# Decoder block on one Trainium2 core: matmuls without a reader placed in TensorE's waits of the prologue

## Chip, core and metric

The kernel runs on one NeuronCore of a Trainium2 chip. The metric is the device time of one execution in microseconds (us); lower is better. All engines of the core (TensorE, called PE in the profile; VectorE, DVE; ScalarE, ACT; GpSimd, POOL; SyncE, SP, which issues the DMAs) run instruction streams of their own and meet at semaphores.

## What is computed

One pre-norm decoder layer in float32 on x of 8 sequences x 128 tokens x 128 channels, with 16 heads of 8 channels. Cut to what matters:

```
x = x + attn(layernorm(x))          # qkv projection, rotary embedding, softmax, projection, bias
x = x + xattn(layernorm(x), ctx)    # queries from x, keys and values from ctx, causal mask and padding mask
x = x + moe(layernorm(x))           # 8 experts, top 2, silu(x w1) * (x w3) through w2
# attn:  out = softmax(rope(q) @ rope(k).T * d**-0.5) @ v
```

## The kernel before, in words

Attention is cut into 16 pieces n (8 sequences of self-attention, n = 0 to 7, then 8 of cross-attention) and each piece into 4 units of 4 heads; u = 4n + g is the unit's number. For one piece the flow is:

- **Preparation.** project_qk (L374) multiplies the transposed, normalised input by the rearranged weights: 4 float32 matmuls into one bank. DVE's rope (L813, L814) multiplies by the tables, POOL adds (sum_self, L1050), ACT, DVE and POOL split the result into three bfloat16 pieces (hi_self L626, rest, mid_self L631, lo, repeat_self L769), SP writes them to DRAM (write_parts, L312) and reads them back in stacked form into q_rows and k_rows (read_rows, L298, semaphore stacked[n]).
- **First scores.** scores_a(u) (L401 to L420): 4 matmuls into bank_a; unit 4n waits for stacked[n], every unit from the third on for max_done(u - 1), the maximum of the unit two before it. DVE's maximum(u) (L790) reduces the bank. After a piece's fourth maximum, split_max(n) (L798, L799) makes neg_max_h, TensorE transposes it (max_transpose, L456 to L461), ACT copies it (take_max, L653), and SP puts it into q_rows (put_shift, L318, semaphore shifted[n]).
- **Second scores and values.** scores_b(u) (L431) computes transposed scores with the shift, ACT takes exp (L720), product_v(u) (L451) multiplies by the values two units later (LAG = 2).

scores_a runs LEAD_UNITS = 9 units ahead of scores_b. So TensorE's program has a prologue written out by hand (L498 to L520): transposes and projections of sequences 0 to 5 (start_banks: bank_b0, bank_b1, bank_r0, bank_r1, bank_b0, bank_b1), the value projections (L381), then scores_a(0) to scores_a(8), with the three turn calls (transposes of ctx and of the cross weights, L396) behind units 1, 3 and 5 and max_transpose(0) behind unit 3. After that comes one loop over n and g in which the same order repeats: scores_a(u + 9), scores_b(u), product_v(u - 2), and by g the projection matmul (L534), max_transpose(n + 1), project_qk(n + 6), transposes of results (L561, L570, L595) and the cross projections (L580 to L582). The tail of the kernel is the feed-forward part (up L479 to L481, down L493).

SP's order around the change is fixed: write_parts(3), stack_self(2), put_shift(0), write_parts(4), stack_self(3), then for n = 0: put_shift(1), stack_self(4), write_parts(5); for n = 1: put_shift(2), stack_self(5), write_parts(6). stack_self(p) waits until piece p has landed in DRAM (written[p]).

DVE begins (L914 to L917) with memsets of one_rows, of k_rows 0 and 1, and of q_rows 0, then takes the statistics of sequence 0 when x has arrived. q_zero[0] tells SP that q_rows 0 is cleared. const_h tells that ident_h and causal_h (bfloat16 identity and causal mask, L933, L934) are written.

The loop behind the prologue, and how it starts:

```
for u in range(LEAD_UNITS):
    scores_a(u)
    if u in (1, 3, 5):
        turn(u // 2)
    if u == NU - 1:
        max_transpose(0)
```

Of the kernel before, what the change touches and what calls it, by code (L numbers as in the profile page):

```python
# [48 lines left out]
U32 = mybir.dt.uint32  # L49

P = 128
# [3 lines left out]
GH = 4  # L55
NU = NH // GH
# [12 lines left out]
HB = NB // 2  # L69
# [17 lines left out]
def decoder_block(nc, x, ctx_in, mask, w_qkv, w_proj, b_proj, wq, wk, wv, wo, w_gate, w1, w3, w2, const, out):  # L87
    with ExitStack() as stack:
        def sb(name, shape, dt):
            return stack.enter_context(nc.sbuf_tensor(name, shape, dt))  # L90

        def psum(name):
            return stack.enter_context(nc.psum_tensor(name, [P, 512], F32))

        def sem(name):
            return stack.enter_context(nc.semaphore(name))
# [4 lines left out]
        bank_r = [psum("bank_r0"), psum("bank_r1")]  # L101
        bank_m = psum("bank_m")
# [9 lines left out]
        ident_h = sb("ident_h", [P, P], BF16)  # L112
        causal_h = sb("causal_h", [P, P], BF16)
# [39 lines left out]
        q_rows = sb("q_rows", [ROWS, NB, NH, P], BF16)  # L153
# [50 lines left out]
        const_h = sem("const_h")  # L204
        q_zero = [sem(f"q_zero{b}") for b in range(NB)]
# [9 lines left out]
        qkv_ready, rope_done, v_ready, v_taken = sem("qkv_ready"), sem("rope_done"), sem("v_ready"), sem("v_taken")  # L215
# [149 lines left out]

        @block.tensor
        def _(pe):
            def transpose_x1(group, bank):
                for i, b in enumerate(range(group.start, group.stop)):
                    pe.wait_ge(xn1_done, b + 1)  # L370
                    mm = pe.transpose(bank[:, i * P:(i + 1) * P], xn1[:, b, :], ident)
                mm.then_inc(x1T_ready, 1)

            def project_qk(p, bank):  # L374
                for i in range(4):
                    mm = pe.matmul(bank[:, i * P:(i + 1) * P], wqk[:, i, :], x1T[:, p, :], start=True, stop=True)
                mm.then_inc(qkv_ready, 1)

            def project_v(half, bank):
                for i in range(HB):  # L380
                    mm = pe.matmul(bank[:, i * P:(i + 1) * P], x1T[:, half * HB + i, :], wqkv_sb[:, 2 * P:3 * P],  # L381
                                   start=True, stop=True)
                mm.then_inc(v_ready, 1)

            def turn(i):

                if i == 0:
                    pe.wait_ge(in_ctx, 16)
                    pe.wait_ge(v_taken, 2)
                else:  # L390
                    pe.wait_ge(turned, i)
                if i == 2:
                    pe.wait_ge(in_wx, 64)
                for j in range(4):
                    src = wx_sb[:, j, :] if i == 2 else ctx_sb[:, 4 * i + j, :]
                    mm = pe.transpose(bank_m[:, j * P:(j + 1) * P], src, ident)  # L396
                mm.then_inc(turn_ready, 1)

            def scores_a(u):
                n, g = divmod(u, NU)  # L400
                b = n % NB  # L401
                if g == 0:
                    pe.wait_ge(stacked[n], 32 if n < NB else 48)
                if u == 0:
                    pe.wait_ge(k_ones, 32)
                if u < 2:

                    pe.wait_ge(*((v_taken, 1) if u else (x1T_taken, 2)))
                else:
                    pe.wait_ge(max_done, u - 1)  # L410
                bank = bank_a[u % 2]
                for j in range(GH):
                    h = g * GH + j
                    mm = pe.matmul(bank[:, j * P:(j + 1) * P], q_rows[:, b, h, :], k_rows[:, b, h, :],  # L414
                                   start=(n < NB or j == 0), stop=(n < NB), skip_group_check=True)
                if n >= NB:

                    mm = pe.matmul(bank[:, :], ident_h[:], causal_h[:].unsqueeze(1).to_broadcast([P, GH, P]),  # L418
                                   start=False, stop=True, skip_group_check=True)
                mm.then_inc(sa_ready, 1)  # L420
# [35 lines left out]
            def max_transpose(n):  # L456
                pe.wait_ge(nmh_done, n + 1)
                if n == 0:
                    pe.wait_ge(const_h, 1)
                pe.transpose(bank_n[0:2 * NH, 0:P // 2].bitcast(BF16),  # L460
                             neg_max_h[:, n % 2, :, :].rearrange("p a h -> p (a h)"), ident_h[:]).then_inc(nmT_ready, 1)  # L461
# [33 lines left out]
                mm.then_inc(down_ready, 1)  # L495


            pe.wait_ge(in_const, 16)  # L498
            transpose_x1(norm_groups[0], bank_n)
            pe.wait_ge(in_wqkv, 16)  # L500
            pe.wait_ge(w_swapped, 1)
            pe.wait_ge(x1T_taken, 1)
            project_qk(0, start_banks[0])
            transpose_x1(norm_groups[1], bank_a[0])
            pe.wait_ge(x1T_taken, 2)
            for p in range(1, HB):
                project_qk(p, start_banks[p])
            transpose_x1(norm_groups[2], bank_m)
            project_v(0, bank_a[1])
            pe.wait_ge(x1T_taken, 3)  # L510
            for p in range(HB, START):
                pe.wait_ge(rope_done, p - HB + 1)
                project_qk(p, start_banks[p])
            project_v(1, bank_m)
            for u in range(LEAD_UNITS):
                scores_a(u)
                if u in (1, 3, 5):
                    turn(u // 2)
                if u == NU - 1:
                    max_transpose(0)  # L520
            for n in range(FIRST, TAIL):
                for g in range(NU):
                    u = n * NU + g
# [6 lines left out]
                    if g == 0 and 2 <= n <= NA + 1:  # L530
                        pe.wait_ge(oT_taken, n - 1)
                        if n == 2:
                            pe.wait_ge(in_proj, 32)
                        pe.matmul(bank_m[:, 0:P], attn_oT[:], wproj_sb[:] if n - 2 < NB else wxT[:, 3, :],  # L534
                                  start=True, stop=True).then_inc(proj_ready, 1)
# [222 lines left out]
        def _(dve):  # L758
# [138 lines left out]
            def add_expert(k):  # L897
# [13 lines left out]
                        ins.then_inc(y_part, 1)  # L911
                ins.then_inc(y_taken, 1)

            dve.memset(one_rows[:].bitcast(U32), ONES)  # L914
            for b in range(2):
                dve.memset(k_rows[:, b].bitcast(U32), 0).then_inc(k_zero, 1)
            dve.memset(q_rows[:, 0].bitcast(U32), 0).then_inc(q_zero[0], 1)  # L917
            dve.wait_ge(in_x[0], 16)
            norm_stats(res[:, 0, :], 0)
            dve.wait_ge(in_const, 16)  # L920
# [59 lines left out]
            for n in range(FIRST, TAIL):  # L980
                for g in range(NU):
                    u = n * NU + g
# [197 lines left out]
```

## Time and profile before

| what | value |
|---|---|
| time before, median of 3 runs | 216.1 us (215.72, 216.1, 218.29) |
| the profiled execution, its own time | 215.54 us |
| its span in the trace | 213.5 us |
| PE busy | 190.3 us, 89% of the span |
| DVE, ACT, POOL busy | 149.0, 108.9, 91.6 us |
| mean granted clock of TensorE | 0.967 of full |

The span is shorter than the execution's time by 2.04 us, which lie around it. Times in rows are us from the start of the span. "PEclk" or the granted clock is TensorE's clock as a share of full speed (2.4 GHz); 0.50 is 1.2 GHz. Rows of the timeline merge neighbouring instructions of one line and give start, duration, engine, line, operation, output and inputs, count, and in brackets the idle time ahead of the group and what ended it. A float32 matmul appears as two instructions, a bfloat16 one as one. The duration of one matmul holds its latency as well; groups that follow each other closely start at a shorter distance than they last.

### The profile page before, as it was taken

The numbers are of one execution on the slowest core, as the hardware profiler recorded it, in microseconds if no ns is written. First come the engines' busy times: TensorE is split into PE (matmuls) and PEld (weight loads), VectorE is DVE, ScalarE is ACT, GpSimd is POOL, SyncE is SP. The second block draws the span as 40 slices with busy tenths as digits, with TensorE's granted clock in tenths as the row PEclk, the third lists the DMA queues.
The fourth block names the chain that finished last, engine by engine and source line by source line (L and its number), as shares of the span: only waits on it lengthen the run. The fifth ranks groups of instructions, "written<-read, shape, count | busy, mean of one in ns | idle before, by whom it ended". The sixth has DMA issues, their size and how long they took to land.

```text
span 213.5 us, 5092 instructions
## 1 busy us (share of the span) xinstructions
PE 190.3 (89%) x1812; PEld 147.0 (69%) x1812; DVE 149.0 (70%) x442; ACT 108.9 (51%) x232; POOL 91.6 (43%) x144
## 2 busy tenths in 40 slices
PE   0688459977999999999999979899999999999993
PEld 0487348755766677767666646588888888888883
DVE  7588765775887777888898875876656555545554
ACT  8576644746677667676647666522237322232320
POOL 7253241556222112765656666454333444333300
PEclk9999965899999999999999997999999999999999
DMA  4926786454446676445634463000000001000001
GB/s 114 242 55 142 161 191 145 95 119 111 112 95 130 141 149 147 107 110 111 140 92 149 152 191 108 2 0 5 0 0 0 3 0 49 0 3 0 0 0 49
DMA packets 32833, 18.25 MB, mean 85 GB/s; under 512 B 22738, under 2 KB 31130, under 8 KB 32810
## 3 DMA queue, kind: packets, MB, share of 16 engines
q1 hardware_dynamic: 32810, 17.95, 35.8%
q8 instruction: 14, 0.23, 0.4%
q14 instruction: 9, 0.07, 0.1%
HBM read 11.35 MB, written 5.77 MB: 80 GB/s over the span
## 4 chain that ended last, share of the span: by engine, by line
PE 58%; DVE 12%; POOL 3%; issue 3%; ACT 1%; DVEq 0%; ACTq 0%
PE bank_r L493 13%; PE bank_r L451 5%; PE bank_a L414 4%; PE bank_b L431 4%; PE bank_b L479 3%; PE bank_b L481 3%; PE bank_b L480 3%; PE bank_a L479 3%; PE bank_a L480 3%; PE bank_a L481 3%; PE bank_m L561 3%; DVE neg_max L790 3%; PE bank_m L534 2%; PE bank_a L418 2%; DVE xn L780 2%
## 5 line engine op out<-in xcount | busy, mean ns | idle before, releaser
L790 DVE TENSOR_REDUCE neg_max<-bank_a 128x4 f32<-128x512 f32 x64 | 43.1, 678 | 4.3 <-PE bank_a L414 4.2
L720 ACT ACTIVATE probs<-bank_b 128x512 f32<-128x512 f32 x64 | 37.8, 599 | 11.6 <-PE bank_b L431 11.6
L493 PEld LDWEIGHTS bank_r<-w_sb,hid 128*128 128x128 f32 x256 | 30.7, 192 | 1.2
L493 PE MATMUL bank_r<-w_sb,hid 128*128 128x128 f32 x256 | 31.1, 275 | 0.0
L414 PE MATMUL bank_a<-k_rows,q_rows 96*128 96x128 bf16 x256 | 26.1, 230 | 4.0 <-DMA k_rows<-scratch 3.3
L664 ACT ACTIVATE silu_sb<-bank_a 128x512 f32<-128x512 f32 x16 | 9.6, 598 | 35.1 <-PE bank_a L481 35.0
L451 PE MATMUL bank_r<-probs,v_aug 128*9 128x128 f32 x512 | 26.8, 283 | 0.0
L431 PE MATMUL bank_b<-q_rows,k_rows 96*128 96x128 bf16 x256 | 26.2, 227 | 0.0
L1106 POOL TENSOR_SCALAR_AFFINE_SELECT probs<-probs 128x512 f32<-128x512 f32 x32 | 20.6, 653 | 12.1 <-ACT probs L720 11.9
L414 PEld LDWEIGHTS bank_a<-k_rows,q_rows 96*128 96x128 bf16 x256 | 17.5, 103 | 10.1 <-DMA k_rows<-scratch 3.9
L431 PEld LDWEIGHTS bank_b<-q_rows,k_rows 96*128 96x128 bf16 x256 | 19.8, 102 | 4.7 <-issue 0.6
L907 DVE SCALAR_TENSOR_TENSOR res<-bank_r,gates,res 128x128 f32<-128x128 f32 x64 | 18.0, 344 | 6.2 <-PE bank_r L493 6.2
L1076 POOL TENSOR_SCALAR w_hi<-w_sb 128x512 fp32r<-128x512 f32 x14 | 8.7, 620 | 31.2 <-PE bank_b L481 31.2
L895 DVE TENSOR_TENSOR hid<-bank_a,silu_sb 128x512 f32<-128x512 f32 x16 | 11.0, 689 | 11.9 <-ACT silu_sb L664 11.9
L1078 POOL TENSOR_TENSOR w_lo<-w_sb,w_hi 128x512 fp32r<-128x512 f32 x14 | 18.0, 1284 | 1.2
L895 DVE TENSOR_TENSOR hid<-bank_b,silu_sb 128x512 f32<-128x512 f32 x16 | 11.1, 691 | 10.5 <-ACT silu_sb L664 10.5
L1040 POOL TENSOR_SCALAR veps<-mv 128x1 f32<-128x1 f32 (+2 forms) x19 | 3.7, 193 | 33.6 <-DVE mv L777 33.4
L780 DVE TENSOR_SCALAR xn<-res,mv,rstd 128x128 f32<-128x128 f32 x24 | 9.7, 419 | 9.4 <-POOL rstd L1042 9.3
L664 ACT ACTIVATE silu_sb<-bank_b 128x512 f32<-128x512 f32 x16 | 9.6, 598 | 13.1 <-PE bank_b L481 13.1
L715 ACT ACTIVATE r_sb<-bank_r 128x512 f32<-128x512 f32 x16 | 9.6, 597 | 12.3 <-PE bank_r L451 12.3
L479 PE MATMUL bank_a<-x_hi,w_lo 128*128 128x512 f32 x32 | 13.9, 435 | 0.0
L479 PE MATMUL bank_b<-x_hi,w_lo 128*128 128x512 f32 x32 | 12.9, 404 | 0.0
(138 smaller groups left out, 381.7 us busy)
## 6 DMA issues: line engine op xcount, KB each, us to landing
q_rows<-scratch SPq DMA_DIRECT2D x16, 192.0 KB, 3.6
k_rows<-scratch SPq DMA_DIRECT2D x16, 192.0 KB, 3.9
w_sb<-in_L_ffn_w_dram SPq DMA_DIRECT2D x12, 256.0 KB, 3.5
scratch<-parts SPq DMA_DIRECT2D x8, 320.0 KB, 3.1
scratch<-parts_x SPq DMA_DIRECT2D x8, 320.0 KB, 3.6
q_rows<-fresh_rows SPq DMA_DIRECT2D x8, 72.0 KB
ctx_sb<-in_ctx_dram SPq DMA_DIRECT2D x1, 512.0 KB, 4.7
res<-in_x_dram SPq DMA_DIRECT2D x1, 256.0 KB, 3.9
```

The lines of the kernel that those rows point to most:

```text
L414: mm = pe.matmul(bank[:, j * P:(j + 1) * P], q_rows[:, b, h, :], k_rows[:, b, h, :], start=(n < NB or j == 0), stop=(n < NB), skip_group_c ...
L431: mm = pe.matmul(bank_b[u % 2][:, j * P:(j + 1) * P], k_rows[:, b, h, :], q_rows[:, b, h, :], start=True, stop=True)
L451: mm = pe.matmul(bank_r[n % 2][32 * j:32 * j + DH + 1, g * P:(g + 1) * P], v_aug[:, n % NB, g * GH + j, :], probs[:, u % PR, j * P:(j + 1) ...
L479: pe.matmul(bank[:, :], w_lo[:, k % 2, a, cs], x_hi[:, hs, :].rearrange("p b t -> p (b t)"), start=True, stop=False)
L493: mm = pe.matmul(bank_r[k % 2][:, bb * P:(bb + 1) * P], hid[:, k % 2, c, bb * P:(bb + 1) * P], w2_sb[:, k % NE, c, :], start=(c == 0), sto ...
L664: act.activation(silu_sb[:, c, :], up_banks[c][0][:, :], ACT.Silu).then_inc(silu_done, 1)
L720: act.activation(probs[:, u % PR, :], bank_b[u % 2][:, :], ACT.Exp, scale=SCALE)\
L790: dve.tensor_reduce(neg_max[:, n % 2, g * GH:(g + 1) * GH], bank_a[u % 2][:, :].rearrange("p (h k) -> p h k", h=GH), AX.X, ALU.max, negate ...
L895: dve.tensor_tensor(hid[:, k % 2, c, :], up_banks[c][1][:, :], silu_sb[:, c, :], ALU.mult).then_inc(hid_done, 1)
L907: ins = dve.scalar_tensor_tensor(out=res[:, b, :], in0=bank_r[k % 2][:, bb * P:(bb + 1) * P], scalar=gates[:, b, e:e + 1], in1=res[:, b, : ...
L1078: pool.tensor_tensor(w_lo[:, k % 2], w13_sb[:, e], w_hi[:, k % 2].bitcast(F32), ALU.subtract).then_inc(w_split, 1)
L1106: pool.affine_select(out=probs[:, u % PR, :], in_=probs[:, u % PR, :], compare_op=ALU.is_ge, fill=0.0, base=0, pattern=[[0, GH], [1, P]], ...
```

## The change

TensorE gets a helper keep_warm(count, bank, left, right) that issues count matmuls of 512 columns (bfloat16) into a bank that is overwritten later without being read. It is called:

- 9 times 512 columns at the very start, from the cleared q_rows 0, into bank_m, behind a wait on q_zero[0];
- 2 ahead of scores_a(0), from ident_h and causal_h into bank_r[1], behind waits on const_h and on rope_done of 4 (bank_r[1] is read by rope(3));
- 5 between turn(1) and max_transpose(0), 2 behind max_transpose(0), and 6 behind scores_a(7), all into bank_r[1].

DVE clears q_rows 0 first, ahead of one_rows and k_rows, where it had cleared it last. Nothing is removed.

```
             def keep_warm(count, bank, left, right):
                 for _ in range(count):
                     pe.matmul(bank[:, :], left, right, start=True, stop=True, skip_group_check=True)
...
+            pe.wait_ge(q_zero[0], 1)
+            keep_warm(9, bank_m, q_rows[:, 0, 0, :], q_rows[:, 0, 0:GH, :])
             pe.wait_ge(in_const, 16)
             transpose_x1(norm_groups[0], bank_n)
...
             project_v(1, bank_m)
+            pe.wait_ge(const_h, 1)
+            pe.wait_ge(rope_done, HB)
+            keep_warm(2, bank_r[1], ident_h[:], causal_h[:].unsqueeze(1).to_broadcast([P, GH, P]))
             for u in range(LEAD_UNITS):
                 scores_a(u)
                 if u in (1, 3, 5):
                     turn(u // 2)
                 if u == NU - 1:
+                    keep_warm(5, bank_r[1], ident_h[:], causal_h[:].unsqueeze(1).to_broadcast([P, GH, P]))
                     max_transpose(0)
+                    keep_warm(2, bank_r[1], ident_h[:], causal_h[:].unsqueeze(1).to_broadcast([P, GH, P]))
+                if u == 2 * NU - 1:
+                    keep_warm(6, bank_r[1], ident_h[:], causal_h[:].unsqueeze(1).to_broadcast([P, GH, P]))
...
+            dve.memset(q_rows[:, 0].bitcast(U32), 0).then_inc(q_zero[0], 1)
             dve.memset(one_rows[:].bitcast(U32), ONES)
             for b in range(2):
                 dve.memset(k_rows[:, b].bitcast(U32), 0).then_inc(k_zero, 1)
-            dve.memset(q_rows[:, 0].bitcast(U32), 0).then_inc(q_zero[0], 1)
             dve.wait_ge(in_x[0], 16)
```

## Rows read from the trace of the kernel before

**Rows 1.** The page, part 2: granted clock in 40 slices, tenths of full speed.
```profile
PEclk9999965899999999999999997999999999999999
```
**Rows 2.** Busy time by stretch: length, busy us (count) by engine, PEclk, DMA.
```profile
28.84:39.01 10.17, 8.35 (x69) 6.48 (x70) 6.59 (x16) 3.74 (x10) 2.67 (x4) 0.50 0.77 156
...
127.76:131.20 3.44, 3.44 (x30) 2.15 (x31) 1.50 (x7) 1.81 (x4) 2.37 (x6) 0.50 0.60 195
```
**Rows 3.** One line, L376 on PE, in three stretches: duration ns min/median/max.
```profile
L376 PE MATMUL bank_b<-x1T,wqk x8: 421/421/553, 7.3 to 8.9; 128*128 128x128 f32 x8
...
L376 PE MATMUL bank_b<-x1T,wqk x16: 275/275/377, 17.8 to 19.6; 128*128 128x128 f32 x16
...
L376 PE MATMUL bank_n<-x1T,wqk x8: 421/421/582, 35.2 to 36.9; 128*128 128x128 f32 x8
```
**Rows 4.** Timeline of PE, 6 to 32 us: the waits that the change fills.
```profile
6.39 0.45 PE L371 MATMUL bank_n<-consts,xn 128*128 128x128 f32 x1 [6.39 <-DVE xn L780]
...
21.69 0.62 PE L414 MATMUL bank_a<-k_rows,q_rows 96*128 96x128 bf16 x8 [0.90 <-DMA k_rows<-scratch]
...
26.21 0.23 PE L460 MATMUL bank_n<-ident_h,neg_max_h 128*32 128x128 bf16 x1 [1.77 <-DVE neg_max_h L799]
27.17 0.62 PE L414 MATMUL bank_a<-k_rows,q_rows 96*128 96x128 bf16 x8 [0.73 <-DMA k_rows<-scratch]
...
31.27 1.03 PE L414 MATMUL bank_a<-k_rows,q_rows 96*128 96x128 bf16 x8 [1.71 <-DMA k_rows<-scratch]
```
**Rows 5.** Waits of DVE from 9 to 21.7 us, the longest: total, times, longest.
```profile
DVE xn L780 <- POOL rstd L1042: 0.9, 1, 0.9
```
**Rows 6.** Timeline of PE: a 512-column bfloat16 matmul and the next start.
```profile
68.94 0.38 PE L418 MATMUL bank_a<-causal_h,ident_h 128*128 128x512 bf16 x1
69.16 0.39 PE L431 MATMUL bank_b<-q_rows,k_rows 96*128 96x128 bf16 x4
```
**Rows 7.** Timeline of PE, 33 to 46.3 us: at the granted 0.50, and behind it.
```profile
33.28 0.63 PE L431 MATMUL bank_b<-q_rows,k_rows 96*128 96x128 bf16 x4
33.71 0.63 PE L414 MATMUL bank_a<-k_rows,q_rows 96*128 96x128 bf16 x4
...
35.24 2.08 PE L376 MATMUL bank_n<-x1T,wqk 128*128 128x128 f32 x8
37.11 0.63 PE L414 MATMUL bank_a<-k_rows,q_rows 96*128 96x128 bf16 x4
...
39.59 0.22 PE L460 MATMUL bank_n<-ident_h,neg_max_h 128*32 128x128 bf16 x1
39.74 0.40 PE L414 MATMUL bank_a<-k_rows,q_rows 96*128 96x128 bf16 x4
...
40.63 0.40 PE L414 MATMUL bank_a<-k_rows,q_rows 96*128 96x128 bf16 x4
...
42.95 0.39 PE L414 MATMUL bank_a<-k_rows,q_rows 96*128 96x128 bf16 x4
...
46.21 0.49 PE L534 MATMUL bank_m<-wproj_sb,attn_oT 128*128 128x128 f32 x2 [1.28 <-ACT attn_oT L748]
```
**Rows 8.** Timeline of DVE, start of the span: the memset of q_rows 0.
```profile
3.48 0.91 DVE L917 MEMSET q_rows<- 96x1024 uint32 x1 [0.16 <-issue]
```
**Rows 9.** One line, L298 on SP: k_rows 3, then 4, with both reads' landing.
```profile
L298 SPq DMA_DIRECT2D k_rows<-scratch x1: 704/704/704, 30.7 to 30.7; - x1
...
DMA to landing us min/median/max: 4.6/4.7/4.8
...
L298 SPq DMA_DIRECT2D k_rows<-scratch x1: 585/585/585, 35.2 to 35.2; - x1
...
DMA to landing us min/median/max: 3.5/3.7/3.8
```
**Rows 10.** Timeline of DVE: maximum(12) and the end of the split behind it.
```profile
38.03 0.68 DVE L790 TENSOR_REDUCE neg_max<-bank_a 128x4 f32<-128x512 f32 x1
...
38.98 0.18 DVE L799 TENSOR_TENSOR neg_max_h<-neg_max,neg_max_h 128x16 bf16<-128x16 f32 x1
```

More of the change, by code:

```diff
@@ L495, in down @@
                 mm.then_inc(down_ready, 1)
+            pe.wait_ge(q_zero[0], 1)
+            keep_warm(9, bank_m, q_rows[:, 0, 0, :], q_rows[:, 0, 0:GH, :])
             pe.wait_ge(in_const, 16)
@@ L514, in _ @@
             project_v(1, bank_m)
+            pe.wait_ge(const_h, 1)
+            pe.wait_ge(rope_done, HB)
+            keep_warm(2, bank_r[1], ident_h[:], causal_h[:].unsqueeze(1).to_broadcast([P, GH, P]))
             for u in range(LEAD_UNITS):
@@ L519, in _ @@
                 if u == NU - 1:
+                    keep_warm(5, bank_r[1], ident_h[:], causal_h[:].unsqueeze(1).to_broadcast([P, GH, P]))
                     max_transpose(0)
+                    keep_warm(2, bank_r[1], ident_h[:], causal_h[:].unsqueeze(1).to_broadcast([P, GH, P]))
+                if u == 2 * NU - 1:
+                    keep_warm(6, bank_r[1], ident_h[:], causal_h[:].unsqueeze(1).to_broadcast([P, GH, P]))
             for n in range(FIRST, TAIL):
@@ L912, in add_expert @@
                 ins.then_inc(y_taken, 1)
+            dve.memset(q_rows[:, 0].bitcast(U32), 0).then_inc(q_zero[0], 1)
             dve.memset(one_rows[:].bitcast(U32), ONES)
@@ L916, in _ @@
                 dve.memset(k_rows[:, b].bitcast(U32), 0).then_inc(k_zero, 1)
-            dve.memset(q_rows[:, 0].bitcast(U32), 0).then_inc(q_zero[0], 1)
             dve.wait_ge(in_x[0], 16)
```

## The prediction

> **What bounds the kernel now.** I read the page's clock line first. It is full almost everywhere, with a dip in slices 6 to 8 and a small one in slice 25 of 40 [rows 1]. A table of busy time by stretch places them: from 28.84 to 39.01 us the granted clock is 0.50 (1.2 GHz), and again from 127.76 to 131.20 us [rows 2]. In the second, PE is busy in all 3.44 us; in the first it is busy for 8.35 of 10.17 us, and the PE timeline shows one wait in it, 1.71 us ahead of scores_a(8) at 31.27 us [rows 4]. So from 31.27 us to 39.01 us TensorE works without a pause at half clock. Over the whole span PE is busy 89%, more than any other engine, so behind the prologue PE is what the loop waits for.
>
> The clock line hides one thing. It prints full clock for the start as well, but the same projection matmul (L376) takes 421 ns at 7.3 us, 421 ns at 35.2 us where 0.50 is granted, and 275 ns at 17.8 us [rows 3]. So the work near 7.3 us runs at the low level too, though the column says otherwise. What PE did before the recorded fall: it waited 0.90 us ahead of 21.69, 1.77 us ahead of 26.21, 0.73 us ahead of 27.17 [rows 4]. The change puts its matmuls into these waits.
>
> **Price of a fill matmul.** The nearest row is the causal one, 512 columns of bfloat16 from the same two tiles: the next group starts 0.22 us after it at full clock [rows 6]. At half clock no such row exists; four score matmuls of 128 columns there are 0.43 us apart (33.28 to 33.71) [rows 7]. So a fill costs 0.22 us at full and 0.43 us at half clock.
>
> **The nine at the start.** DVE's memset of q_rows 0 takes 0.91 us [rows 8]. Moved from last to first it starts where DVE starts, near 0.9 us, so PE may go at about 1.9 us. I take the half-clock price: 9 x 0.43 = 3.9 us, end near 5.8 us. The first real matmul waits for DVE's xn until 6.39 us [rows 4]; 0.6 us remain. At the full price they end near 3.9 us. Cost nothing; if the fill ended 0.5 us late, the first projection would be late by as much. DVE's memsets are the same four in another order, their sum ends at the same time, and SP's wait for cleared k_rows has other memsets and const_h behind it, so the move costs nothing.
>
> What do they gain? At best TensorE is at full clock from about 7 us and the projections up to 15 us take two thirds or half as long. But from 9 to 21.7 us none of DVE's waits names PE: the longest is for POOL's rstd, 0.9 us [rows 5], and the two others, shorter, are for ACT. The path to scores_a(0) goes through rope, split, write to DRAM and read back, and PE waits 0.90 us for that read [rows 4]. So a faster PE only waits longer. I count zero. The ends: no loss beyond those 0.5 us, and at most 0.9 us of gain, that longest DVE wait, if a PE result is hidden ahead of it.
>
> **The two ahead of scores_a(0).** 2 x 0.22 = 0.44 us inside 0.90 us of idle time: hidden. Their added waits are on const_h, set by DVE well before, and on rope(3). Behind them on PE stands scores_a(0), which needs stacked[0], written after rope(3) is long issued. Zero; at half clock 0.86 us still fits, just.
>
> **The five and two around max_transpose(0).** PE goes idle at 26.21 - 1.77 = 24.44 us. Five end at 24.44 + 1.1 = 25.5 us, before neg_max_h, for which the transpose starts at 26.21. Two more fit into the 0.73 us ahead of 27.17 (0.44 us). Hidden [rows 4, 6]. **The six behind scores_a(7).** PE goes idle at 31.27 - 1.71 = 29.56 us; 29.56 + 6 x 0.22 = 30.9 us, ahead of the landing at 31.27. Hidden. So at full clock all fills are free.
>
> **What they buy.** In the stretch from 24.44 to 31.27 us PE idled for 1.77 + 0.73 + 0.20 + 1.71 = 4.4 us, and the fills put 13 x 0.22 = 2.9 us of work there (the 0.20 is a wait between units that also stands earlier). I take it that this keeps the clock at 2.4 GHz throughout. Then what follows 31.27 us is worked out as a queue, since halving PE's 7.74 us (3.9 us saved) is only the upper end:
>
> - scores_a(8) starts at 31.27 in both; it waits for a DMA that no step of the change moves.
> - Units 8 to 11 now go at the pace of DVE's maxima, 0.68 us each at most; product_v(0) and the projection of sequence 6 follow. The projection took 2.08 us at half clock [rows 7] and takes about 1.0 at full. PE is ready for scores_a(12) at about 34.9 us instead of 37.11.
> - scores_a(12) needs stacked[3]. Its second read was issued at 30.7 us and landed after 4.8 us [rows 9], so at 35.5 us. SP issued it behind the write of piece 4, none of which waits for PE's speed. So scores_a(12) starts at 35.5 instead of 37.11: 1.6 us gained, and the DMA is late next.
> - From there two units of 0.89 us each (39.74 to 40.63 at full clock) [rows 7] bring PE to max_transpose(2) at 35.5 + 1.78 = 37.3 us. DVE's side: maximum(12) starts a group's own 0.40 us after scores_a(12) [rows 7], at 35.9, and the split ends 38.98 + 0.18 - 38.03 = 1.13 us after the start of that maximum [rows 10], at 37.05. PE decides: 37.3 against 39.59 us [rows 7], rounded for overlap in the first unit to 37.2. Gain 2.4 us.
> - From 39.59 us on, the clock before was full too, so all keeps its distance. Does a transfer catch it? Piece 4's read was issued at 35.2 us and landed after 3.8 us, at 39.0 [rows 9]; it stands behind the write of the same piece and not behind PE. scores_a(16), at 42.95 before [rows 7], comes at 40.6, so 1.6 us remain. From piece 5 on the reads are issued behind put_shift, which PE's transposes let go, so they come earlier with PE. None binds. The wait of 1.28 us ahead of 46.21 [rows 7] is for ACT, DVE and POOL work that itself follows from PE's results, so it moves along. After that PE bounds the loop and the 2.4 us arrive at the end.
>
> The sum: 0 + 0 + 0 - 2.4 us against the profiled execution's own 215.54 us (span 213.5 plus 2.04 around it) gives 213.1 us. That execution lies 0.56 us below the median of 216.1; the same gain from the median gives 213.7. I take 213.4 us. About 2% is what a measurement of this kernel can tell from no change, 4.3 us here; the forecast lies within it.
>
> One rule of the Trainium skill would make it smaller. Its page "TensorE: Matmul & The Clock Gate", section "Part 1: The HAM clock gate", says that for modelling the ramp penalty is under 1% of a typical kernel's span; by it at most 2.1 us of 213.5 could be had. The trace here does not agree by itself: the recorded half-clock stretches are 10.17 and 3.44 us long [rows 2].
>
> **The rivals.**
>
> (A) The fill does not hold the clock, or only delays its fall by some microseconds. For it: PE was busy at full clock with short waits before the second fall as well, where the change puts nothing, and from 25.5 to 26.2 us it still idles. Against: the worst hole, 1.77 us, shrinks to 0.7. Then part of the 2.4 us stays lost; with half of it, 215.54 - 1.2 = 214.3 us; with none 215.5 to 216.1. I put the case at 215.3 us. Chance 0.16.
>
> (B) More than forecast. stacked[3] landed after 4.8 us, but the next read of this kind after 3.8 [rows 9]; at that the gain is 3.4 us. The later half-clock stretch, 3.44 us with PE always busy, costs up to 1.7 us; the kernel now arrives there at another moment and may miss it: 2.4 + 1.7 = 4.1, with both 5.1 us, that is 210.4 to 211.4 us. For it: the fall there follows waits of PE whose place moves. Against: the waits remain, so it can as well come twice. Chance 0.12.
>
> (C) The gain is absorbed behind the prologue, at the 1.28 us wait ahead of 46.21 us or at the work of ACT and POOL there. For it: PE waits for ACT, not the other way round [rows 7]. Against: its input comes from PE's projection of sequence 7. If POOL starts no earlier, the gain is 0 to 1 us: 215.2 us. Chance 0.06.
>
> (D) Slower: the fills run at half clock and push the real work. Place: PE's program order ahead of scores_a(8). If the clock is low there, six fills cost 2.6 us and end at 29.56 + 2.6 = 32.2 us, 0.9 late for the 31.27; five ahead of max_transpose(0) end at 26.6, 0.4 late. It decides as soon as a fill costs more than 1.71 / 6 = 0.29 us. The half-clock stretch stays as well. 216.1 + 0.9 + 0.4 = 217.4 us. For it: full clock at 24 us was reached only some microseconds after 7.3 us. Against: with the nine early ones it comes sooner. Chance 0.07.
>
> **The numbers.** The forecast, clock held and 2.4 us gained (212.2 to 214.9), has 0.59. The range must leave out no more than 0.2: from 211.3, taking in the milder part of B, to 216.2, taking in A and C. Only B's full case lies beyond 2% faster: with some of the forecast's own spread 0.12. Slower by over 2% would be above 220.4 us, beyond D: 0.03. Within 2%: 0.85.
>
> **What would show it.** Right: the granted clock between 28 and 40 us at full; L376 near 7.3 and near 34 us at 275 ns; idle time ahead of scores_a(12) that ends with the landing of k_rows near 35.5 us; max_transpose(2) near 37.2 us; scores_a(0), max_transpose(0) and scores_a(8) where they were (21.7, 26.2, 31.3 us). Wrong in the main step: a 0.50 stretch in the prologue. Wrong in the zeros: scores_a(0) well ahead of 21.7 us. Wrong in the carry: max_transpose(2) early, but the projection matmul at 46.21 us not.

## The result, and the profile after

Over 20 executions the changed kernel takes 213.4 us in the median (211.81 to 216.72), the kernel before 215.72 us in the 20 beside it. The ratio is 0.9887, 95% interval 0.9867 to 0.9907: 2.4 us less, within 2%. The profiled execution took 213.04 us, with a span of 211.3 us against 213.5. Ratios leave out executions more than 1.5% above the fastest of the same kernel (three of the changed kernel's twenty, at 214.99, 216.25 and 216.72 us), so a median beside one can differ a little from it.

The page of the changed kernel, its PE row and the clock line, which answers to [rows 1]:

```profile
PE 195.9 (93%) x1836; PEld 148.0 (70%) x1836; DVE 148.5 (70%) x442; ACT 108.9 (52%) x232; POOL 91.3 (43%) x144
...
PEclk9999999999999999999999975999999999999999
```

The dip in slices 6 to 8 is gone. The later one is still there and has grown. Busy time by stretch of the changed kernel (columns as in [rows 2]) says by how much:

```profile
28.84:39.01 10.17, 9.23 (x121) 6.07 (x120) 7.96 (x18) 5.63 (x14) 3.99 (x5) 1.00 0.70 150
124.42:131.25 6.83, 6.83 (x53) 4.65 (x50) 4.20 (x23) 3.81 (x10) 4.17 (x8) 0.50 0.30 94
```

The stretch from 28.84 to 39.01 us is granted 1.00 instead of 0.50, and TensorE issues 121 matmuls in it instead of 69, some of the six last fills among them. At the end of attention the half clock lasts 6.83 us instead of 3.44.

PE's timeline of the changed kernel, which answers to [rows 4, 7]; L371 is the fill, L419 scores_a, L465 max_transpose, L548 the projection:

```profile
2.04 4.02 PE L371 MATMUL bank_m<-q_rows 96*128 96x512 bf16 x9 [2.04 <-DVE q_rows L928]
6.44 0.45 PE L376 MATMUL bank_n<-consts,xn 128*128 128x128 f32 x1 [0.38 <-DVE xn L794]
...
21.12 0.62 PE L419 MATMUL bank_a<-k_rows,q_rows 96*128 96x128 bf16 x8 [0.52 <-DMA k_rows<-scratch]
...
23.58 1.24 PE L371 MATMUL bank_r<-causal_h,ident_h 128*128 128x512 bf16 x5
25.64 0.23 PE L465 MATMUL bank_n<-ident_h,neg_max_h 128*32 128x128 bf16 x1 [0.82 <-DVE neg_max_h L813]
25.80 0.61 PE L371 MATMUL bank_r<-causal_h,ident_h 128*128 128x512 bf16 x2
26.63 0.62 PE L419 MATMUL bank_a<-k_rows,q_rows 96*128 96x128 bf16 x8 [0.22 <-DMA k_rows<-scratch]
...
28.65 1.46 PE L371 MATMUL bank_r<-causal_h,ident_h 128*128 128x512 bf16 x6
30.72 0.62 PE L419 MATMUL bank_a<-k_rows,q_rows 96*128 96x128 bf16 x8 [0.61 <-DMA k_rows<-scratch]
...
34.53 0.40 PE L419 MATMUL bank_a<-k_rows,q_rows 96*128 96x128 bf16 x4
...
36.53 0.22 PE L465 MATMUL bank_n<-ident_h,neg_max_h 128*32 128x128 bf16 x1
...
43.15 0.49 PE L548 MATMUL bank_m<-wproj_sb,attn_oT 128*128 128x128 f32 x2 [1.27 <-ACT attn_oT L762]
```

The reader is to see three things. In this profile every fill ends before the wait it stands in would have ended: each group behind one still waits for DVE or a DMA, 0.22 to 0.82 us. max_transpose(2) starts at 36.53 us instead of 39.59, 3.06 us earlier, and the projection at 43.15 instead of 46.21, again 3.06. And scores_a(0), which was to stay where it was, starts at 21.12 instead of 21.69, 0.57 us earlier. So of the 3.06 us, 2.49 come between scores_a(0) and max_transpose(2), and 0.57 before. The first matmul of down (L493 before, L498 now), behind the last attention work, starts at 139.22 us instead of 141.42, and 2.2 us are also left at the end, in the span: across the longer half clock near 125 us about 0.9 went back.

### The profile page after: what moved, and what is told of

It reads as the page before. It is cut to its first block, busy times and chain, and to the rows that moved or that the text cites. A ratio compares the mean times of both kernels' runs of the same rounds, so it can differ in the third digit from the quotient of the medians.

```text
span 211.3 us, 5141 instructions
## 1 busy us (share of the span) xinstructions
PE 195.9 (93%) x1836; PEld 148.0 (70%) x1836; DVE 148.5 (70%) x442; ACT 108.9 (52%) x232; POOL 91.3 (43%) x144
## 4 chain that ended last, share of the span: by engine, by line
PE 61%; DVE 11%; POOL 3%; issue 3%; ACT 1%; DVEq 0%; ACTq 0%
PE bank_r L498 14%; PE bank_r L456 6%; PE bank_b L436 4%; PE bank_a L419 4%; PE bank_b L484 4%; PE bank_b L486 4%; PE bank_b L485 4%; PE bank_a L485 3%; PE bank_a L484 3%; PE bank_a L486 3%; PE bank_m L575 3%; DVE neg_max L804 3%; PE bank_m L548 2%; PE bank_a L423 2%; PE bank_n L594 2%
## 5 line engine op out<-in xcount | busy, mean ns | idle before, releaser
L498 PEld LDWEIGHTS bank_r<-w_sb,hid 128*128 128x128 f32 x256 | 30.7, 192 | 1.2
L498 PE MATMUL bank_r<-w_sb,hid 128*128 128x128 f32 x256 | 31.1, 275 | 0.0
L419 PE MATMUL bank_a<-k_rows,q_rows 96*128 96x128 bf16 x256 | 24.7, 221 | 2.2 <-DMA k_rows<-scratch 1.4
L456 PE MATMUL bank_r<-probs,v_aug 128*9 128x128 f32 x512 | 26.6, 281 | 0.0
L436 PE MATMUL bank_b<-q_rows,k_rows 96*128 96x128 bf16 x256 | 25.5, 223 | 0.0
L419 PEld LDWEIGHTS bank_a<-k_rows,q_rows 96*128 96x128 bf16 x256 | 16.3, 98 | 9.1 <-issue 3.0
L436 PEld LDWEIGHTS bank_b<-q_rows,k_rows 96*128 96x128 bf16 x256 | 19.1, 100 | 4.7 <-issue 0.6
```

What stands on the lines that cost most here:

```text
L436: mm = pe.matmul(bank_b[u % 2][:, j * P:(j + 1) * P], k_rows[:, b, h, :], q_rows[:, b, h, :], start=True, stop=True)
L456: mm = pe.matmul(bank_r[n % 2][32 * j:32 * j + DH + 1, g * P:(g + 1) * P], v_aug[:, n % NB, g * GH + j, :], probs[:, u % PR, j * P:(j + 1) ...
L498: mm = pe.matmul(bank_r[k % 2][:, bb * P:(bb + 1) * P], hid[:, k % 2, c, bb * P:(bb + 1) * P], w2_sb[:, k % NE, c, :], start=(c == 0), sto ...
```

## The experiments

The distance from scores_a(0) to max_transpose(2) is a good gauge, since it leaves out when the first data came. It stands beside the time of each kernel below.

| kernel | scores_a(0) to max_transpose(2), us | median, us | ratio to before, 95% interval |
|---|---|---|---|
| before | 39.59 - 21.69 = 17.90 | 215.72 | 1 |
| changed | 36.53 - 21.12 = 15.41 | 213.40 | 0.9887 (0.9867 to 0.9907) |
| e1 inner fills only | 37.11 - 21.70 = 15.41 | 213.54 | 0.9837 (0.9775 to 0.9898) |
| e2 nine only | 38.97 - 21.24 = 17.73 | 215.78 | 0.9972 (0.9943 to 1.0002) |
| e3 six only | 38.47 - 21.95 = 16.52 | 215.84 | 0.9919 (0.9877 to 0.9960) |
| e4 without the six | 38.99 - 21.33 = 17.66 | 215.51 | 0.9974 (0.9943 to 1.0005) |
| e5 memset order only | 39.04 - 21.76 = 17.28 | 216.27 | 0.9986 (0.9954 to 1.0017) |
| e6 dense start | 37.24 - 21.83 = 15.41 | 213.63 | 0.9867 (0.9817 to 0.9917) |
| e7 twelve for six | 37.80 - 21.68 = 16.12 | 214.08 | 0.9882 (0.9843 to 0.9921) |
| e8 changed, and late fill | 37.03 - 21.70 = 15.33 | 211.87 | 0.9786 (0.9749 to 0.9824) |
| e9 all long waits | 36.72 - 21.49 = 15.23 | 211.87 | 0.9793 (0.9756 to 0.9831) |
| e10 half the fills | 37.31 - 21.73 = 15.58 | 214.06 | 0.9875 (0.9820 to 0.9930) |
| e11 late fill only | 38.41 - 21.07 = 17.34 | 215.28 | 0.9953 (0.9926 to 0.9981) |

The kernel before was measured anew beside each group of runs: 216.08 us in the median beside e1 to e4, 216.09 beside e5 to e8, 216.21 beside e9 to e11. So kernels are compared by their ratios, and not by their medians. The gauge comes from one profiled execution of each kernel.

**e1, the fills without the nine.**

```
-            pe.wait_ge(q_zero[0], 1)
-            keep_warm(9, bank_m, q_rows[:, 0, 0, :], q_rows[:, 0, 0:GH, :])
...
-            dve.memset(q_rows[:, 0].bitcast(U32), 0).then_inc(q_zero[0], 1)
             dve.memset(one_rows[:].bitcast(U32), ONES)
...
+            dve.memset(q_rows[:, 0].bitcast(U32), 0).then_inc(q_zero[0], 1)
             dve.wait_ge(in_x[0], 16)
```

> The change without its first part: no nine matmuls at the start, and DVE's memsets in the old order; the 2 + 5 + 2 + 6 behind the projections stay. Theory (the clock that stays up between 28.8 and 39 us is the whole gain, the nine are worth nothing): time within 0.3% of the changed kernel, ratio to the kernel before 0.989; granted clock full in the prologue; from scores_a(0) to max_transpose(2) 15.4 us as in the changed kernel (17.9 before). Rival (the nine, or DVE clearing q_rows 0 first, brought the 0.57 us by which scores_a(0) started earlier in the changed kernel's profile): scores_a(0) back at 21.7 us and the ratio 0.992 or more.

The gauge is 15.41 us, the same as with the nine, and the ratio is no worse. The nine are worth nothing that can be measured: the interval, from four executions, is wide, but it lies no higher than the changed kernel's. scores_a(0) was at 21.70 us; but the time did not follow it, so the rival fell (e5 and e11 settle where the 0.57 us came from). One thing was not expected, a half-clock stretch behind the prologue that neither the kernel before nor the changed kernel has in its profile (busy time by stretch of e1):

```profile
42.00:44.00 2.00, 0.72 (x13) 0.39 (x10) 1.66 (x5) 1.11 (x3) 1.08 (x2) 1.00 0.81 172
44.00:46.00 2.00, 2.00 (x24) 1.20 (x24) 1.34 (x4) 0.72 (x3) 1.94 (x3) 0.66 0.00 0
46.00:48.00 2.00, 2.00 (x18) 1.19 (x16) 0.84 (x2) 1.59 (x4) 1.71 (x5) 0.50 0.63 152
```

It follows the wait for attn_oT, in which PE is busy for 0.72 of 2 us. The fills do not bring it: in e2, e5 and e11 nothing is filled between 7 and 100 us, and they have one there as well, near 47 us.

**e2, the nine alone.**

```
-            pe.wait_ge(const_h, 1)
-            pe.wait_ge(rope_done, HB)
-            keep_warm(2, ...)
...
-                    keep_warm(5, ...)
...
-                    keep_warm(2, ...)
-                if u == 2 * NU - 1:
-                    keep_warm(6, ...)
```

> Only the nine matmuls at the start and the new order of DVE's memsets; none of the later fills. Theory: no gain, ratio 1.000 with 0.3% around it, half clock between 28.8 and 39 us as before, projection matmuls near 7.3 us at 421 ns. Rival: scores_a(0) at 21.1 us instead of 21.7 and a ratio near 0.997.

Busy time by stretch of e2:

```profile
26.00:30.00 4.00, 2.74 (x21) 2.41 (x20) 2.55 (x5) 2.53 (x6) 1.99 (x3) 0.57 0.84 183
30.00:36.00 6.00, 5.03 (x42) 4.10 (x43) 3.77 (x8) 2.19 (x5) 1.40 (x2) 0.50 0.65 144
```

Half clock as in the kernel before, though from 26.6 to 36.8 us, gauge 17.73 us, ratio 0.9972 with 1.000 inside its interval; a gain of up to 0.6% is inside it too. The page's clock line of e2 shows one thing more:

```profile
PEclk9999955995999999999999999999999999999999
```

There is half clock again near 47 to 54 us (slice 10), and none near 128 us, though nothing fills a wait there. So the late stretch can stay away by itself in an execution.

**e3, the six alone.**

```
-            keep_warm(9, ...)
...
-            keep_warm(2, ...)
...
-                    keep_warm(5, ...)
...
-                    keep_warm(2, ...)
```

DVE's memsets are in the old order too.

> Of all fills only the six behind scores_a(7), where the clock before had just fallen. Theory: the waits of 1.77 and 0.73 us around max_transpose(0) let the clock fall near 28.8 us as before, the six then run at half clock (0.43 us each, 2.6 us), end near 32 us and start scores_a(8) 0.5 to 0.9 us late; the dense work may bring the clock back some microseconds earlier; ratio 0.996 to 1.004. Rival (the six alone hold the clock): no half clock in the prologue, ratio 0.989.

PE's timeline and busy time of e3:

```profile
26.46 0.29 PE L465 MATMUL bank_n<-ident_h,neg_max_h 128*32 128x128 bf16 x1 [1.64 <-DVE neg_max_h L808]
...
30.07 2.76 PE L371 MATMUL bank_r<-causal_h,ident_h 128*128 128x512 bf16 x6
32.63 0.64 PE L419 MATMUL bank_a<-k_rows,q_rows 96*128 96x128 bf16 x8
```

```profile
30.00:32.00 2.00, 2.00 (x8) 0.83 (x7) 1.76 (x4) 0.79 (x3) 0.67 (x1) 0.50 0.72 143
32.00:34.00 2.00, 1.82 (x18) 1.10 (x17) 0.91 (x2) 0.46 (x1) 0.00 (x0) 0.83 0.82 227
```

The clock had fallen; the six took 2.76 us at half clock and started scores_a(8) 6.17 us behind max_transpose(0), 1.1 us later than the 5.06 of before. That part of the theory held. The rest did not: full clock was back before 33 us and not at 39, so the gauge is 16.52 us, 1.4 better than before. In this profile fills at half clock cost their time, and more came back by the earlier end of the half clock. That the fills brought this end is supported by the other profiles without fills there (before, e2, e5, e11): half clock lasted some 10.2 us in each, here 6.8. It rests on one profile. The gain did not reach the end of that execution: it took 216.23 us, with half clock near 47 and 125 us as well. The ratio 0.9919 is below the 0.996 expected, but the ten executions run from 212.95 to 216.32 us, and their median, 215.84, is close to the 216.08 of the kernel before. A gain in time is therefore not firmly shown.

**e4, all but the six.** Its edit takes out `keep_warm(6, ...)` and its `if`.

> The change without the six behind scores_a(7); the nine, the two, the five and the two stay. Theory (what matters is the stretch up to 28.8 us): the clock is held past 28.8 us; whether the 1.71 us wait ahead of scores_a(8) then lets it fall near 32 us is open; if it holds, ratio 0.989, if it falls there, the cold stretch is later and as costly, ratio 0.995 to 1.0. Rival (only the sum of fills counts): clock falls at 28.8 us as before.

Busy time by stretch of e4:

```profile
28.00:31.00 3.00, 0.98 (x10) 0.45 (x8) 2.65 (x7) 1.49 (x4) 1.69 (x3) 1.00 0.82 191
31.00:33.00 2.00, 1.95 (x19) 1.64 (x20) 1.29 (x2) 0.63 (x2) 0.00 (x0) 0.57 1.08 245
33.00:38.00 5.00, 5.00 (x45) 3.96 (x43) 2.55 (x6) 1.75 (x5) 0.93 (x2) 0.50 0.63 123
```

The clock passed 28.8 us, and fell near 31.3, just behind the wait left open (PE busy for 0.98 of 3 us). The gauge is 17.66: nearly all is lost again. So neither the fills of the first wait alone (e4) nor those of the second alone (e3) keep the clock from falling. That only the sum counts fell: the clock held past 28.8 us.

**e5, the memset order alone.** Only the line with q_rows moves to the front of DVE's memsets.

> The kernel before with DVE's memset of q_rows 0 moved to the front and nothing else. In the three profiles with this order (changed kernel, e2, e4) the statistics of sequence 1 began at 6.33, 6.33 and 6.60 us, in the three with the old order (before, e1, e3) at 6.94, 6.84 and 6.74. Theory A (the order of memsets leaves the DMA of x its way earlier): they begin near 6.4 us, scores_a(0) near 21.2 us, ratio 0.997. Theory B (the nine matmuls, or chance, did it): near 6.8 us, scores_a(0) near 21.7 us, ratio 1.000.

The statistics of sequence 1 began at 6.91 us and scores_a(0) at 21.76: theory B. Later profiles settle it further. e11 has neither the order nor the nine, and had 6.38 and 21.07 us; e7 has both, and had 6.96 and 21.68. These statistics wait for the DMA of x, and they begin between 6.33 and 6.96 us in the profiles, with either order. So the 0.57 us in the profile of the changed kernel are chance.

**e6, a denser start.**

```
+            dve.memset(silu_sb[:, 0, :].bitcast(U32), ONES).then_inc(fill_set, 1)
...
+            fill = silu_sb[:, 0, :].bitcast(BF16)
+            pe.wait_ge(fill_set, 1)
+            keep_warm(10, bank_m, fill[:, 0:P], fill[:, 0:512])
             transpose_x1(norm_groups[0], bank_n)
+            keep_warm(1, ...)
...
             project_qk(0, start_banks[0])
+            keep_warm(1, ...)
             transpose_x1(norm_groups[1], bank_a[0])
+            keep_warm(1, ...)
```

> The changed kernel with a denser start: ten fills from a tile set to ones ahead of the first transpose instead of nine from zeros, and one more behind the first transpose, one behind the first projection and one behind the next transposes; DVE has one more memset of about 0.45 us at its start. Theory (at the start the clock matters to nobody, since DVE's rope waits for POOL and ACT): even if full clock comes 5 us earlier, with projection matmuls at 275 ns near 11 us, scores_a(0) stays at 21.1 to 21.8 us and the ratio to the kernel before is 0.989, as for the changed kernel. Rival (early full clock is worth what it saves in PE time): scores_a(0) a microsecond or more earlier and ratio 0.984.

One line of e6 on PE, the first projection and then the next; duration min/median/max:

```profile
L382 PE MATMUL bank_b<-x1T,wqk x8: 275/314/422, 7.7 to 8.7; 128*128 128x128 f32 x8
...
L382 PE MATMUL bank_b<-x1T,wqk x7: 421/421/580, 8.7 to 12.5; 128*128 128x128 f32 x7
```

For a moment there was full clock (275 ns at 7.7 us); by 8.7 us it was gone. scores_a(0) was at 21.83 us, after the expected range by a hair, gauge 15.41, ratio as for the changed kernel. Early full clock that is used by one projection is worth nothing; full clock held to 15 us was not reached, so for that the theory rests on DVE's waits [rows 5]. Half clock came from 8.3 to 15.2 and again from 45.9 to 52.7 us, and as in e2 there was none near 125 us. This run differs from the nine in number, in rows and in values at once, so it does not say which of them called the clock.

**e7, twelve for six.** `keep_warm(6, ...)` becomes `keep_warm(12, ...)`.

> The changed kernel with twelve instead of six fills behind scores_a(7). Theory (fills are free only inside the wait of 1.7 us): 12 x 0.22 = 2.6 us end 0.9 us after the landing that scores_a(8) waits for; scores_a(8) 0.9 us later against max_transpose(0) than in the changed kernel. Of this the later wait of scores_a(12) for stacked[3] takes back a part, since that landing does not move: time 0 to 0.9 us over the changed kernel, ratio 0.989 to 0.993. Rival (a fill pushes all behind it one for one): ratio 0.993.

PE's timeline of e7:

```profile
26.21 0.23 PE L465 MATMUL bank_n<-ident_h,neg_max_h 128*32 128x128 bf16 x1 [0.82 <-DVE neg_max_h L813]
...
29.41 2.76 PE L371 MATMUL bank_r<-causal_h,ident_h 128*128 128x512 bf16 x12
32.00 0.61 PE L419 MATMUL bank_a<-k_rows,q_rows 96*128 96x128 bf16 x8
...
34.66 1.16 PE L381 MATMUL bank_n<-x1T,wqk 128*128 128x128 f32 x8
...
37.80 0.22 PE L465 MATMUL bank_n<-ident_h,neg_max_h 128*32 128x128 bf16 x1 [0.31 <-DVE neg_max_h L813]
```

Twelve at full clock take the 2.76 us that six took at half. scores_a(8) comes 32.00 - 26.21 = 5.79 us behind max_transpose(0), against 5.08 in the changed kernel: 0.71 later. The gauge is later by the same 0.71 (16.12), so stacked[3] gave nothing back. The medians differ by 0.7 us too, but the kernel before was 0.37 us slower beside e7, and the ratios, 0.9882 and 0.9887, are alike; by the time the cost is not shown, by the profile it is.

**e8, one more fill behind the loop's steady part.**

```
+                            if n == NA - 2:
+                                pe.wait_ge(max_done, UNITS)
+                                keep_warm(5, bank_a[1], ident_h[:], ...)
                             pe.wait_ge(xn_done, n - 1)
```

> The changed kernel with five more fills (bank_a[1]) at the one long wait behind the loop's steady part, ahead of the transpose of xn in piece n = 14 (1.23 us of wait ahead of 122.49 us), where the granted clock falls 2 us later for 6.8 us. Theory (that wait brings the fall, as in the prologue): no half clock between 122 and 131 us; the half-clock stretch there cost up to half of 6.8 us of PE work, less what waits for DVE, so 1 to 2.5 us; ratio to the kernel before 0.978 to 0.984. Rival (the sparse work of the last pieces lets it fall anyway): half clock stays, ratio 0.989.

Busy time by stretch of e8:

```profile
44.00:46.00 2.00, 2.00 (x22) 1.25 (x21) 1.34 (x4) 0.47 (x3) 1.94 (x3) 0.55 0.73 148
46.00:50.00 4.00, 4.00 (x38) 2.71 (x35) 2.50 (x7) 2.56 (x6) 2.75 (x5) 0.50 0.51 106
...
122.00:132.00 10.00, 8.87 (x101) 5.42 (x97) 7.36 (x28) 6.81 (x17) 7.14 (x13) 1.00 0.53 160
```

No half clock between 122 and 132 us any more, ratio 0.9786. The profile alone would prove little, since e2 and e6 have none there without this fill; the ratio does, as its interval (0.9749 to 0.9824) lies below the changed kernel's (0.9867 to 0.9907), and four of the seven executions had a mean granted clock of 0.999 or more, against one of the changed kernel's twenty. The profiled execution was the slowest of its seven (213.41 us), and shows why: the half clock of e1, near 45 us, here from 44.2 to 51.0.

**e9, all long waits, without the nine.** To e1 are added the fill of e8 and these, five each:

```
                     if g == 0 and 2 <= n <= NA + 1:
+                        if n == 2:
+                            keep_warm(5, bank_r[0], ident_h[:], ...)
                         pe.wait_ge(oT_taken, n - 1)
...
+                            if n == 2:
+                                keep_warm(5, bank_r[1], ident_h[:], ...)
                             pe.wait_ge(xn_done, n - 1)
```

> Without the nine at the start and with DVE's old order; the 2 + 5 + 2 + 6 of the prologue; five more at each of three waits of over a microsecond behind it: ahead of the projection of piece 2 (1.28 us, bank_r[0]), ahead of the transpose of xn of piece 2 (bank_r[1]), and ahead of that of piece 14 (bank_a[1]). Theory (a wait of over a microsecond among sparse work is where the clock can fall, wherever it stands): full clock from the first rise to the end of attention in every execution, time 211.5 to 211.9 us, ratio 0.978, and a smaller spread than e8's, whose profile fell to half clock at 45 us. Rival (the fills of piece 2 hold up real work): 212.5 us or more.

The page's clock line of e9:

```profile
PEclk9999999999999999999999999999999999999999
```

Full clock in all 40 slices, but for the start of the span, for which the line does not tell the level (see the last section). Six executions took 211.54 to 211.92 us, each at a mean granted clock of 0.998 or more. The ratio, 0.9793, equals e8's; what is gained over e8 is its slow tail. This kernel beats both kernels of the case.

**e10, half the fills (1, 3, 1, 3), no nine.** DVE's memsets are in the old order.

> The prologue fills alone, cut to 1 + 3 + 1 + 3 (eight instead of fifteen), no nine. Theory: the effect depends on how much of the waits is filled; at half of it the clock falls in the prologue in some executions, ratio 0.990 to 0.998. Rival (a few matmuls in each wait are enough): clock full in the prologue, ratio 0.984 to 0.989 as in e1.

Busy time by stretch of e10:

```profile
28.00:30.00 2.00, 2.00 (x18) 1.94 (x16) 1.42 (x3) 0.76 (x2) 1.42 (x3) 0.50 0.99 224
30.00:32.00 2.00, 2.00 (x20) 1.24 (x17) 1.85 (x5) 0.98 (x3) 0.67 (x1) 0.71 0.63 132
```

The clock fell near 28 us as before, but was back near 31, after some 3.4 us, and the gauge is 15.58: in this profile most of the gain was there although the clock had fallen. The ratio 0.9875 lies with e1, so of the two the rival came closer on the time, though its clock was not full. Four executions are few; e1 and e10 can't be told apart by them.

**e11, the late fill alone in the kernel before.**

> The kernel before with only the five fills ahead of the transpose of xn of piece 14, nothing in the prologue. Theory (the two half-clock stretches are independent and each costs its own): half clock from 28.8 to 39 us as before, none near 128 us; about 1.5 us gained by itself, ratio 0.992 to 0.994, which with the 0.988 of the prologue fills makes e8's 0.979. Rival (the late stretch is only a consequence of the moment at which the kernel arrives there): no gain.

Busy time by stretch of e11:

```profile
30.00:36.00 6.00, 5.41 (x43) 4.49 (x44) 3.95 (x8) 2.37 (x6) 1.40 (x2) 0.50 0.73 163
46.00:50.00 4.00, 3.98 (x39) 2.50 (x37) 2.46 (x7) 2.10 (x5) 3.77 (x6) 0.54 0.41 100
124.00:132.00 8.00, 6.90 (x81) 4.09 (x82) 5.56 (x20) 4.95 (x14) 6.09 (x12) 1.00 0.66 198
```

The late stretch is absent, the one of the prologue stays, and here one near 47 us stood as well. That the late one is absent in one profile says little (e2, e6); the ratio's interval lies below 1. The ratio 0.9953 is 1.0 us, less than the 1.5 expected; times the changed kernel's 0.9887 it gives 0.984, less gain than e8's 0.9786, and the intervals (0.9926 to 0.9981, 0.9749 to 0.9824) are wide enough for either. So the rival fell as to the time, and the late fill gains by itself; whether it gains more behind the prologue's fills stays open.

## Why the prediction was right, and where it missed

**The main step held.** The half-clock stretch went, and the queue worked out behind scores_a(0) gave 37.2 - 21.7 = 15.5 us up to max_transpose(2); measured were 15.41, in three profiles. The forecast gain there was 2.4 us, the measured one 2.49. The six profiles with all fills of the prologue (changed, e1, e6 to e9) have full clock from 21 to 44 us, and their gauges lie at 15.2 to 15.4, or 16.1 with e7's six fills too many; before, e2, e4, e5 and e11 have half clock for 7 to 10 us of it and lie at 17.3 to 17.9. e2 and e4 have fills too, so the clock is the cause and not some other effect of the fills.

**The carry held.** The 3.06 us at 36.53 us were still 3.06 at the projection.

**The zeros held, one marker did not.** No worth of the nine and of the memset order was measured (e1, e2, e5). The nine ended at 6.06 us, not at 5.8, and 0.38 us of wait were left. But the prediction expected them to bring full clock near 7 us. One line of the changed kernel, L381 on PE, shows that they did not:

```profile
L381 PE MATMUL bank_b<-x1T,wqk x8: 421/421/555, 7.3 to 9.0; 128*128 128x128 f32 x8
...
L381 PE MATMUL bank_n<-x1T,wqk x8: 275/275/377, 33.4 to 34.3; 128*128 128x128 f32 x8
```

Still 421 ns at 7.3 us, with 4.02 us of fill just ahead. The result stood only because the step's worth did not depend on it.

**One link of the queue was named wrongly.** Its step "the DMA is late next" let PE be ready for scores_a(12) 13.2 us behind scores_a(0) (34.9 - 21.7), and put scores_a(12) behind the landing of stacked[3], at 13.8 (35.5 - 21.7). In the changed kernel the read landed earlier, and the wait for it was short (the read on SP, and the weight load of scores_a(12), PEld):

```profile
L298 SPq DMA_DIRECT2D k_rows<-scratch x1: 707/707/707, 30.1 to 30.1; - x1
...
DMA to landing us min/median/max: 4.3/4.3/4.4
```

```profile
34.53 0.23 PEld L419 LDWEIGHTS bank_a<-k_rows,q_rows 96*128 96x128 bf16 x4 [0.17 <-DMA k_rows<-scratch]
```

The landing took 4.3 to 4.4 us, not 4.8; the weight load waited 0.17 us for it, not 0.6, and scores_a(12) started at 34.53, 13.41 us behind scores_a(0). Nor did that wait set max_transpose(2). DVE did (timeline of DVE, against [rows 10], and of PE):

```profile
34.58 0.42 DVE L827 TENSOR_TENSOR rot<-bank_n,trig 128x256 f32<-128x256 f32 x1 [0.81 <-PE bank_n L381]
34.92 0.41 DVE L828 TENSOR_TENSOR rot_sw<-bank_n,trig 128x256 f32<-128x256 f32 x1
35.25 0.68 DVE L804 TENSOR_REDUCE neg_max<-bank_a 128x4 f32<-128x512 f32 x1
...
36.20 0.18 DVE L813 TENSOR_TENSOR neg_max_h<-neg_max,neg_max_h 128x16 bf16<-128x16 f32 x1
```

```profile
33.39 1.16 PE L381 MATMUL bank_n<-x1T,wqk 128*128 128x128 f32 x8
...
35.97 0.41 PE L456 MATMUL bank_r<-probs,v_aug 128*9 128x128 f32 x8
```

rope(6) waits for PE's projection and stands ahead of maximum(12) on DVE, so maximum(12) starts 0.72 us after scores_a(12) and its split ends at 36.38. In the kernel before, the transpose starts 0.23 us after the product_v group ahead of it, here 0.56. The test is e7: there scores_a(12) did not wait for the DMA, and still max_transpose(2) came 37.80 - 34.66 = 3.14 us behind the start of the projection, as in the changed kernel (36.53 - 33.39 = 3.14). Only in e9 was the DMA late enough, 0.36 us on PE, that PE came last. As terms of the sum, the start of scores_a(12) was put 0.4 us late and the way from there to max_transpose(2) 0.3 us short (1.7 against 2.00); that the two nearly cancel is luck. (By its own terms the prediction's 37.05 us for DVE are 37.03; nothing hangs on it.)

**The total is in part luck.** In the profiles 2.49 us came from the clock in the prologue, 0.57 from data that happened to come early, and about 0.9 went back in the late stretch: 2.2 us of span. The execution's own time fell by 2.5 us, since 1.74 us lie around the span instead of 2.04. Apart from the first none of these was forecast, and they nearly cancel. So the median, 213.4 us, meets the forecast of 213.4 more closely than its steps deserve.

**Rival A** fell for the prologue in the profiles, and was right about what happens with part of the work: in e4 the fall is only delayed, to 31.3 us. Two of the changed kernel's twenty executions, at 216.25 and 216.72 us, had a mean granted clock of 0.960, which lies in the range of the kernel before (0.952 to 0.968 in nearly all of its executions). There the gain was lost; where the clock fell in them no profile shows. **Rival B** named two things that matter. The landing took 4.4 us, between its 3.8 and 4.8, and at 3.8 its gain would by the prediction's own terms be 3.0 and not 3.4 us, as PE was ready only at 34.9. The late stretch did not vanish in the profile but doubled, which cost about 0.9. In the execution at full clock throughout it must have vanished: that one took 211.81 us, while the ten at a mean clock of 0.984 took 213.04 to 213.69. The rival's 210.4 to 211.4 us were reached by none of the twenty. **Rival C** did not occur. **Rival D** had about the right price (e3: scores_a(8) 1.1 us late for the 0.9 worked out) and the wrong sum, as it left out that the half clock can end earlier behind fills: e3 took 212.95 to 216.32 us and not 217.4.

The figure of the Trainium skill that was weighed ("TensorE: Matmul & The Clock Gate", "Part 1: The HAM clock gate": a ramp penalty under 1% of a typical kernel's span) is said there of the ramp, the matmuls ahead of the first rise of the clock. The prediction took it as a bound for all half-clock time. As such it did not hold: the change gains 1.1%, and filling every long wait behind the first rise gains 1 - 0.9793 = 2.1% (1.7 to 2.4). The measurement decides against the bound; of the ramp itself no run here shows a cost.

## What to carry to other kernels

Read the granted clock beside the waits: work at half clock on a path where TensorE is never idle is a loss that no busy share shows, and matmuls in the waits ahead of it give it back for nothing as long as each group ends inside its wait. Fill every long wait of a sparse stretch, for one left open can lose nearly all of the gain (e4), and look behind the part first filled, where other waits can let the clock fall in some executions only (e1, e8). Since such a fall comes in some executions only, judge it by many of them, and not by one profile (e2 and e6 lack the late stretch without a fill for it). Fills where nobody waits for TensorE's result, as the nine here, can be left out.

## What the runs showed of the hardware that was not expected

The clock column shows 1.00 for the start of the span in every kernel, while the same matmul takes 421 ns near 7.3 us in all of them but e6, and 275 ns at true full clock; durations, not the column, tell the level until its first change. The moments at which the clock changes differ between executions of like kernels (the fall in the prologue came at 28.8 us in the kernel before and ahead of 27 us in e2, whose only fills lie ahead of 6.1 us), and with them the time: e9, which leaves no half clock, has all six executions within 0.4 us, the changed kernel its twenty within 4.9. And a stretch of real matmuls alone did not bring the clock back quickly: from 31.27 us PE worked without a pause until 39.01 at half clock [rows 2, 7], and in e4 from 31.3 to 38.1 us; in e3, with the six fills ahead, it was back before 33 us.
